# The call lists of all engines laid out anew, with TensorE's calls grouped by array use

**Profiler page.** How to read it: one execution, slowest core, us unless ns; L and a number is a source line. 1 busy time by engine, 2 the same in 40 slices (tenths; PEclk the granted TensorE clock), 3 DMA queues, 4 the chain that set the end, 5 groups by cost and what they waited for, 6 DMA issues and landing times.

```text
span 181.7 us, 4393 instructions; the slowest of 8 cores (178.6 to 181.7 us)
## 1 busy us (share of the span) xinstructions
PE 172.5 (95%) x1148; PEld 119.2 (66%) x1148; DVE 155.2 (85%) x496; ACT 140.6 (77%) x402; POOL 121.2 (67%) x219
## 2 busy tenths in 40 slices
PE   4859999999999999999999999999999999999984
PEld 4635566555656766557558565666576888789964
DVE  0575899999999989999999999999996469999930
ACT  2086999999989999999999999969978563413050
POOL 3202353959899999898997999969899953316000
PEclk9996999999999999999999999999999999999999
DMA  5966300656845868574747677666764100000012
GB/s 127 203 142 145 98 5 0 179 164 170 227 133 127 219 181 236 130 205 120 206 107 205 189 212 191 186 154 170 220 187 110 32 0 2 0 4 19 10 29 61
DMA packets 21000, 23.20 MB, mean 128 GB/s; under 512 B 10360, under 2 KB 15056, under 8 KB 20976
## 3 DMA queue, kind: packets, MB, share of 16 engines
q1 hardware_dynamic: 15216, 14.82, 30.9%
q0 software_dynamic: 2880, 7.18, 14.8%
q10 hardware_dynamic: 2880, 0.92, 2.2%
HBM read 3.24 MB, written 0.52 MB: 21 GB/s over the span
## 4 chain that ended last, share of the span: by engine, by line
PE 48%; issue 12%; DVE 9%; POOL 5%; ACT 2%; DVEq 1%; POOLq 0%; ACTq 0%
PE bank L359 9%; PE bank L325 9%; PE bank L475 5%; PE bank L301 5%; DVE sc L875 4%; PE bank L461 3%; POOL sc L586 3%; PE bank L428 3%; PE bank L430 3%; POOL pT L219 2%; PE bank L280 2%; DVE w_in L898 2%; PE bank L335 2%; PE bank L282 2%; PE bank L281 2%
## 5 line engine op out<-in xcount | busy, mean ns | idle before, releaser
L666 ACT ACTIVATE sc<-sc,negmax 128x384 f32<-128x384 f32 (+3 forms) x128 | 70.3, 556 | 1.4 <-DVE negmax L875 1.3
L586 POOL TENSOR_SCALAR sc<-sc,rinv 128x384 f32<-128x384 f32 (+1 forms) x96 | 51.1, 546 | 9.6 <-DVE rinv L885 8.7
L875 DVE CUSTOM_DVE_ANT_0 sc<-bank,mask 128x384 f32<-128x384 f32 (+3 forms) x128 | 55.6, 478 | 1.9 <-PE bank L325 1.8
L325 PE MATMUL bank<-k_sb,q_sb 64*128 64x128 f32 (+3 forms) x256 | 41.4, 452 | 0.2 <-DVE negmax L875 0.2
L359 PE MATMUL bank<-pT,v 128*64 128x384 f32 (+2 forms) x248 | 35.4, 406 | 0.0
L325 PEld LDWEIGHTS bank<-k_sb,q_sb 64*128 64x128 f32 x256 | 21.6, 188 | 14.9 <-issue 9.7
L219 POOL DMA_DIRECT2D pT<-squares x48 | 24.7, 518 | 4.5 <-issue 2.5
L219 POOL DMA_DIRECT2D pT<-w_in x42 | 21.7, 519 | 5.0 <-DVE w_in L898 2.9
L666 ACT ACTIVATION_READ_ACCUMULATOR sc<-sc,negmax 128x1 f32 x128 | 24.8, 194 | 0.0
L359 PEld LDWEIGHTS bank<-pT,v 128*64 128x64 f32 x248 | 15.9, 136 | 13.4 <-issue 10.5
L898 DVE STREAM_TRANSPOSE squares<-sc 128x1024 f32<-128x1024 f32 (+1 forms) x23 | 23.4, 1042 | 1.2 <-POOL sc L586 0.4
(11 more groups left out here) (129 smaller groups left out, 294.2 us busy)
## 6 DMA issues: line engine op xcount, KB each, us to landing
pT<-squares SPq DMA_DIRECT2D x70, 80.0 KB, 2.6
pT<-w_in SPq DMA_DIRECT2D x70, 80.0 KB, 2.4
pT<-squares POOLq DMA_DIRECT2D x42, 80.0 KB, 2.6
pT<-w_in POOLq DMA_DIRECT2D x42, 80.0 KB, 2.5
w_in<-in_L_attn_Ks SPq DMA_DIRECT2D x2, 256.0 KB, 7.6
wo_sb<-in_L_attn_O SPq DMA_DIRECT2D x1, 512.0 KB, 6.7
out_x<-y_out SPq DMA_DIRECT2D x4, 128.0 KB, 2.0
pT<-squares SPq DMA_DIRECT2D x10, 48.0 KB, 2.1
```

The lines of the kernel that those rows point to most:

```text
L325: last = nc.tensor.matmul(to[a][:, at:at + m], q_sb[rows, hs % 2, P * i:P * i + P], k_sb[rows, hs % 2, 0:m], start=True, stop=True)
L586: last = nc.gpsimd.tensor_scalar(p, p, rinv[:, h % 2, a, i:i + 1], 1.0, ALU.mult, ALU.mult)
L666: last = nc.scalar.activation(p, p, ACT.Exp, scale=-1.0, bias=negmax[:, he % 2, a, i:i + 1], accum_out=rsum[:, he % 2, a, i:i + 1])
L875: last = nc.vector.tensor_tensor_reduce(out=sc[:, h % 2, a, AT[i]:AT[i] + m], in0=bank_at[f"S{c}{a}", h][:, at:at + m], in1=mask[:, SEQ - ...
```

**Timings so far.**

- time, median of 3: 183.7 us (183.59 to 184.68)
- span of the profiled core: 181.7 us (cores: 178.6 to 181.7)
- that execution's clock of TensorE, mean: 0.991
- TensorE matmul busy: 172.5 us (95%)
- VectorE busy: 155.2 us (85%)
- ScalarE busy: 140.6 us (77%)
- GpSimd busy: 121.2 us (67%)
- one piece of `row_max` (L875), mean: 478 ns, and 82 ns to read its sum
- one piece of `exp` (L666), mean: 556 ns, and 194 ns to read its sum

**Reference program.**

```python
x = x + attention(layernorm(x))      # 16 heads of 64, x is (16, 512, 128), causal softmax, biases
x = x + ffn(layernorm(x))
def ffn(x):                          # fp4_linear rounds both x and w, block by block, then multiplies
    gate = fp4_linear(x, w_gate)     # w_gate, w_up (352, 128), w_down (128, 352)
    y = fp4_linear(x, w_up)
    return fp4_linear(silu(gate) * y, w_down)
```

**Patch.** The calls of the lists of TensorE, GpSimd, ScalarE and VectorE stand in a new order; SyncE's list reads the same. The functions are as before. `warm_end` is called with 53 transposes in all in place of 83. Counted from the two lists, TensorE goes from one use of its array (whole, row halves, column halves) to another 54 times in place of 61. The diff, cut to the beginning and end of TensorE's list, and to the beginnings of the others:

```diff
-            warm(20); x_turn(0); warm(7); biases(); project(0, 1); project(0, 0); project(1, 1); project(1, 0)
-            scores(0, 1); vproj(0); scores(0, 0); scores(0, 2); vproj(1); project(2, 0); scores(1, 0); x_turn(1)
-            project(2, 1); vproj(2); scores(1, 2); scores(1, 1); vproj(3); vproj(4); vproj(5); vproj(6); scores(2, 0)
-            scores(2, 1); project(3, 0); vproj(7); vproj(8); project(3, 1); scores(2, 2); project(4, 1); scores(3, 0)
-            scores(3, 1); scores(3, 2); vproj(9); project(4, 0); project(5, 0); values(0); scores(4, 1); scores(4, 2)
...
-            values_late(15); oproj_late(14); oproj_late(15); gate_up(1, 1); hq_turn(0); xq_turn(2); warm_end(5)
-            gate_up(2, 0); gate_up(2, 1); warm_end(30); xq_turn(3); warm_end(7); gate_up(3, 0); gate_up(3, 1); down(0)
-            hq_turn(1); warm_end(5); warm_end(26); down(1); hq_turn(2); down(2); hq_turn(3); down(3); warm_end(5)
-            warm_end(5)
+            warm(20); x_turn(0); warm(7); biases(); project(0, 0); project(1, 0); project(0, 1); project(1, 1)
+            scores(0, 1); scores(0, 2); scores(1, 2); scores(0, 0); scores(1, 0); scores(1, 1); project(2, 1)
+            vproj(0); project(3, 1); vproj(1); vproj(2); project(2, 0); vproj(3); vproj(4); vproj(5); vproj(6)
+            scores(2, 2); scores(2, 1); x_turn(1); scores(2, 0); project(3, 0); vproj(7); project(4, 1); vproj(8)
+            project(4, 0); vproj(9); scores(3, 0); scores(3, 1); scores(3, 2); scores(4, 1); values(0); project(5, 1)
...
+            gate_up(1, 0); values_late(14); values_late(15); oproj_late(14); oproj_late(15); gate_up(1, 1)
+            warm_end(18); xq_turn(2); warm_end(3); gate_up(2, 0); gate_up(2, 1); warm_end(4); hq_turn(0); warm_end(2)
+            xq_turn(3); warm_end(3); gate_up(3, 0); gate_up(3, 1); warm_end(8); hq_turn(1); down(0); down(1)
+            warm_end(11); hq_turn(2); down(2); warm_end(4); hq_turn(3); down(3)
...
-            load_first(); keep_high(1, 0); take_x(0); keep_high(0, 0); keep_high(2, 0); take_biases(); keep_high(2, 1)
-            keys(0); queries(0); keep_high(0, 1); keep_high(1, 1); queries(1); keys(1); take_v(0); exp(0, 1, 0)
+            load_first(); keep_high(0, 0); take_x(0); take_biases(); keep_high(1, 0); queries(0); keep_high(2, 0)
+            queries(1); keys(0); keep_high(1, 1); keep_high(2, 1); keys(1); keep_high(0, 1); exp(0, 1, 0)
+            exp(0, 1, 1); exp(0, 2, 0); exp(0, 2, 1); exp(1, 2, 0); exp(0, 0, 0); exp(0, 0, 1); exp(1, 2, 1)
+            exp(1, 0, 0); normalise(0, 2); keys(2); take_v(0); keys(3); queries(2); take_v(1); take_v(2); take_v(3)
...
-            x_stat(0); x_var(0); x_norm(0); keep_low(1, 0); x_low(0); keep_low(0, 0); keep_low(2, 0); x_stat(1)
-            keep_low(2, 1); keep_low(1, 1); x_var(1); row_max(0, 1, 0); row_max(0, 1, 1); row_max(0, 0, 0)
+            x_stat(0); x_var(0); x_norm(0); keep_low(0, 0); x_low(0); keep_low(1, 0); x_stat(1); keep_low(2, 0)
+            x_var(1); keep_low(1, 1); row_max(0, 1, 0); row_max(0, 1, 1); row_max(0, 2, 0); row_max(0, 2, 1)
+            row_max(1, 2, 0); row_max(0, 0, 0); row_max(1, 2, 1); row_max(0, 0, 1); row_max(1, 0, 1)
+            row_max(1, 0, 0); keep_low(2, 1); row_max(1, 1, 1); invert(0, 1); invert(0, 0); invert(0, 2)
+            row_max(1, 1, 0); x_norm(1); wf1(); turn(0, 1); turn(0, 2); turn(0, 0); invert(1, 2); row_max(2, 2, 0)
```

More of the change, by code:

```diff
@@ new lines, in _ @@
+            scores(0, 1); scores(0, 2); scores(1, 2); scores(0, 0); scores(1, 0); scores(1, 1); project(2, 1)
+            vproj(0); project(3, 1); vproj(1); vproj(2); project(2, 0); vproj(3); vproj(4); vproj(5); vproj(6)
+            scores(2, 2); scores(2, 1); x_turn(1); scores(2, 0); project(3, 0); vproj(7); project(4, 1); vproj(8)
+            project(4, 0); vproj(9); scores(3, 0); scores(3, 1); scores(3, 2); scores(4, 1); values(0); project(5, 1)
+            project(5, 0); project(6, 0); scores(4, 0); scores(4, 2); scores(5, 0); oproj(0); vproj(10)
@@ new lines, in _ @@
+            project(6, 1); values(1); scores(5, 1); scores(5, 2); scores(6, 1); vproj(11); oproj(1); project(7, 1)
+            values(2); scores(6, 0); scores(6, 2); project(8, 1); project(7, 0); oproj(2); values(3); scores(7, 2)
+            scores(7, 0); scores(7, 1); project(8, 0); oproj(3); vproj(12); vproj(13); project(9, 1); values(4)
+            scores(8, 1); scores(8, 2); scores(8, 0); oproj(4); project(9, 0); project(10, 0); values(5)
+            scores(9, 0); scores(9, 1); scores(9, 2); project(10, 1); oproj(5); project(11, 1); scores(10, 1)
@@ new lines, in _ @@
+            scores(10, 2); scores(10, 0); values(6); project(11, 0); project(12, 1); values(7); scores(11, 1)
+            scores(11, 0); oproj(6); oproj(7); project(12, 0); vproj(14); vproj(15); scores(11, 2); scores(12, 2)
+            scores(12, 0); scores(12, 1); values(8); project(13, 1); project(14, 1); project(13, 0); values(9)
+            scores(13, 2); scores(13, 0); scores(13, 1); project(14, 0); project(15, 0); oproj(8); values(10)
+            scores(14, 1); scores(14, 2); project(15, 1); oproj(9); oproj(10); values(11); scores(15, 2)
@@ new lines, in _ @@
+            scores(15, 1); ffn_weights(); oproj(11); scores(14, 0); scores(15, 0); xq_turn(0); values(12)
+            gate_up(0, 0); gate_up(0, 1); values(13); turn_on_pe(15, 1, 1); oproj(12); turn_on_pe(15, 1, 0)
+            turn_on_pe(15, 2, 0); turn_on_pe(14, 0, 1); oproj(13); turn_on_pe(15, 2, 1); values(14); values(15)
+            oproj(14); oproj(15); turn_on_pe(14, 0, 0); xq_turn(1); turn_on_pe(15, 0, 0); turn_on_pe(15, 0, 1)
+            gate_up(1, 0); values_late(14); values_late(15); oproj_late(14); oproj_late(15); gate_up(1, 1)
@@ L646, in _ @@
[L646 to L650, removed]
+            x_root(0); x_root(1); normalise(0, 1); normalise(0, 0); res_bias(0); res_bias(1); move(0, 0); move(0, 2)
@@ new lines, in _ @@
+            move(0, 1); move(0, 3); normalise(1, 0); move(0, 4); normalise(1, 1); move(0, 5); move(1, 4)
+            normalise(2, 1); move(1, 1); move(1, 5); move(1, 3); normalise(2, 0); move(1, 2); move(1, 0)
+            normalise(3, 0); move(2, 2); normalise(3, 1); move(2, 1); move(2, 3); move(2, 4); move(2, 0); move(2, 5)
+            move(3, 3); move(3, 4); normalise(4, 1); move(3, 5); move(3, 1); move(3, 2); normalise(4, 0); move(3, 0)
+            wf4(); move(4, 3); normalise(5, 1); normalise(5, 0); move(4, 1); move(4, 2); move(4, 4); move(4, 5)
@@ new lines, in _ @@
+            move(4, 0); move(5, 3); move(5, 4); normalise(6, 1); normalise(6, 0); move(5, 2); move(5, 1); move(5, 0)
+            move(5, 5); move(6, 0); move(6, 4); move(6, 2); move(6, 3); normalise(7, 0); normalise(7, 1); move(6, 1)
+            move(6, 5); move(7, 3); move(7, 0); move(7, 5); normalise(8, 1); move(7, 2); normalise(8, 0); move(7, 4)
+            move(7, 1); wf9(); normalise(9, 1); normalise(9, 0); move(8, 2); move(8, 5); move(8, 4); move(8, 3)
+            move(8, 0); move(8, 1); move(9, 4); move(9, 0); move(9, 5); move(9, 2); move(9, 1); move(9, 3)
@@ new lines, in _ @@
+            normalise(10, 0); normalise(10, 1); normalise(11, 1); move(10, 0); move(10, 3); move(10, 2)
+            normalise(11, 0); move(10, 1); move(10, 5); f_root(0); move(10, 4); f_root(1); move(11, 3); move(11, 5)
+            move(11, 1); normalise(12, 1); normalise(12, 0); move(11, 2); move(11, 0); move(11, 4); normalise(13, 1)
+            move(12, 3); move(12, 5); xq_unit(0); normalise(13, 0); move(12, 1); move(12, 0); move(12, 4)
+            move(12, 2); normalise(14, 1); move(13, 5); move(13, 3); move(13, 2); move(13, 4); move(13, 0)
@@ L652, in _ @@
+            move(13, 1); move(14, 1); move(14, 2); move(14, 4); move(14, 3); move(14, 0); normalise(15, 1)
+            move(14, 5); normalise(14, 0); xq_unit(1); hq_unit(0); normalise(15, 0); xq_set(1); f_root(2); xq_unit(2)
+            xq_sign(2); f_root(3); xq_set(2); hq_sign(0); xq_sign(3); xq_unit(3); hq_set(0); xq_set(3); hq_set(1)
+            hq_unit(2)
         @block.scalar
@@ new lines, in _ @@
+            take_v(4); take_v(5); take_v(6); exp(1, 0, 1); take_x(1); exp(1, 1, 0); exp(1, 1, 1); exp(2, 1, 0)
+            keys(4); queries(3); take_v(7); queries(4); take_v(8); take_v(9); normalise(1, 2); exp(2, 1, 1)
+            exp(2, 0, 0); exp(2, 0, 1); exp(3, 0, 0); exp(2, 2, 0); take_z(0); exp(3, 0, 1); exp(2, 2, 1); queries(5)
+            keys(5); normalise(2, 2); queries(6); exp(3, 1, 0); exp(3, 1, 1); exp(3, 2, 0); exp(3, 2, 1); keys(6)
+            exp(4, 1, 0); take_v(10); normalise(3, 2); take_z(1); exp(4, 1, 1); exp(4, 2, 0); exp(4, 0, 0)
@@ new lines, in _ @@
+            exp(4, 2, 1); exp(4, 0, 1); keys(7); take_v(11); normalise(4, 2); exp(5, 2, 0); exp(5, 2, 1); take_z(2)
+            exp(5, 1, 0); exp(5, 1, 1); exp(5, 0, 0); exp(5, 0, 1); normalise(5, 2); queries(7); keys(8); take_z(3)
```

(91 more changed lines are left out.)

54 lines of the change are left out of this document (1 added, 53 removed).

**Outcome.** The edit cost 3.6% of the run time.

The changed kernel takes 190.23 us where the kernel before takes 183.74 us: 1.036 times as long, 95% interval 1.030 to 1.042. It is slower by 6.5 us; the prediction was 183.3 us. Medians here are over all executions of a kernel and ratios over the fast ones alone; in some executions the cores of one die show a lower granted clock and take longer, and leaving those out moves no median by more than 0.9 us.

What follows compares the result with a forecast made beforehand. TensorE was taken to bound the kernel through attention, VectorE's rounding chain after it. The terms gave 183.7 - 0.7 + 1.0 - 0.5 = 183.5 us, likeliest 183.3 us, range 181.2 to 185.4 us.

Steps and rivals of the forecast that it cites:

- TensorE as the bound of attention: First scores to end of attention: TensorE bounds the kernel, busy 107.4 of the 108 us between 40 and 148 us.
- So only gaps can change: Whole kernel: no instruction leaves the bounding work except 30 unread transposes, which lie in waits, so only gaps can change.
- the new layout of the middle: Middle of the kernel: it can only use small gaps; likeliest time put at 183.3 us against the terms' sum of 183.5.
- The changeovers: TensorE's grouping by array use: a changeover costs about 0.1 us; seven fewer give 0.7 us back, nearly all on the path.
- The start: Six calls of scores in a row, ring of seven banks: TensorE stalls 2 to 3 us, counted as 1 us slower.
- The end: Duo 2's rounded-block turn, held by duo 1's down projection: doing that earlier gives back about 0.5 of 0.8 us.
- The strongest way to the other side: Start's stall lost in full, and fewer unread transposes leave TensorE idle until its clock falls: about 186 us.

**Why the prediction was wrong.**

**The main cause.** The new order costs 5.1 us in attention (110.9 us from the first `values` call to the second residual sum, where it was 105.8). TensorE stands idle there for 4.5 us in place of 0.6, and waits for row maxima of VectorE, which waits for normalised scores of GpSimd, which waits for VectorE. The loss hangs on how loaded GpSimd is: when its normalising was cut from 52 to about 26 us of busy time, under both orders, attention took 105.5 against 104.4 us, and 4.0 of the 5.1 us were gone, though TensorE's list, its runs of scores and its ring of banks were as in the changed kernel. How much of the 4.0 us is waiting in queues isn't separated: VectorE's busy time in attention rose by 3.3 us with the new order (98.1 to 101.4) and by 2.0 us with the cut (97.5 to 99.5), so up to 1.3 us can be its instructions taking less time beside GpSimd's. Nor was VectorE or ScalarE lightened in the same way, so it is not shown that only GpSimd's load matters. The second cause is the rounding stretch after attention, 30.1 in place of 27.1 us; with the last part of the lists put back it took 28.0 us, and with the last third back 27.1 us. Two things went the other way: the start was 1.4 us shorter, though not clearly by the new order, and the last steps 0.2 us.

**TensorE as the bound of attention: half right.** It was read from TensorE being busy for 107.4 of 108 us. It was true that any idle time of TensorE there would count. But GpSimd was busy for 98.6 of these 108 us, ScalarE and VectorE for 100, and the prediction took no term for them. Cutting GpSimd's work made even the old order 1% faster, 182.56 us, though TensorE had shown nearly no idle time. The Trainium skill, "Trainium Kernel Development and Optimization", section "Performance Expectations", calls matmul busy time a bad metric for how close a kernel is to the chip's limit, because matmuls are pipelined. This case agrees: 107.4 busy of 108 us left room for 1.4 us in attention.

**"So only gaps can change": right, but only small gains were looked for.** This is the step that failed. The prediction granted the new layout of the middle "only small gaps" and put no loss there. The middle came out 5.1 us longer. Four queues at over 90% that hand work round in a loop have room on the side of loss, and the waits show it: in the changed kernel GpSimd's transfers wait 5.7 us for VectorE in place of 1.0, VectorE waits 3.2 us for GpSimd's normalised scores in place of 0.4, and TensorE 2.8 us for row maxima in place of 0.4. The rounding stretch after the middle had no term for a loss either, and came out 3.0 us longer.

**The changeovers: the size held, the gain did not arrive.** Seven fewer changes of the array's use were to give 0.7 us. The price of about 0.1 us was right for going over to the scores (the way back was not read): also in the changed kernel a matmul of scores starts 0.32 us after the last of a `vproj` (27.04 and 27.36 us), others 0.23 us apart. The Trainium skill, "TensorEngine Tiling (Array Packing)", section "Key Properties", says that a change of tiling mode drains the engine, which agrees with this wider spacing. But no run shows the 0.7 us. TensorE gained 3.9 us of idle time in attention at the same time, and also with GpSimd's work cut, 54 changeovers against 61 left attention 1.1 us longer.

**The start: the stall did not come.** Six calls of scores in a row were to stall TensorE for 2 to 3 us and to cost 1 us. They ran through without a stall, and the first `values` came 1.4 us earlier by the median of the cores:

```profile
15.01 5.13 PE L325 MATMUL bank<-k_sb,q_sb 64*128 64x384 f32 x32 [0.23 <-ACT k_sb L701]
20.07 0.50 PE L280 MATMUL bank<-x_hi,wk_hi 128*128 128x512 f32 x1
```

The size of the row maxima was off. One was put at 0.56 us per piece, instruction and reading of the sum added up, but these overlap: VectorE started pieces of 384 and 128 columns 0.49 and 0.21 us apart, 0.7 us for both, so banks came free sooner. The 1.4 us, though, go with the clock at least as much as with the order. Six of the eight cores of the kernel before had a mean granted clock of 0.57 to 0.81 from 12 to 16 us, after TensorE had been partly idle up to 12 us, and came to the first `values` at 40.1 to 41.5 us; its other two, with 1.00 there, came at 38.6 and 39.8 us. Seven cores of the changed kernel had 1.00 and came at 38.7 to 39.8 us. At the same clock no clear gain is left, and the same start took 40.5 us in the kernel whose last part was put back. So the term was put at 1.0 us of loss and came out at none; what of the 1.4 us is the order's stays open, as the early calls also stand in another order and can have a part in where the clock fell.

**The end: right place, wrong balance.** The down projection of the duo before did hold the turn of a ready block, and in the new order the last turn starts 0.48 us after its block in place of 0.67; that gave 0.2 us, not 0.5. Against it stand 3.0 us that were not seen, so this term was put at 0.5 us of gain and came out at 2.8 us of loss. In the old order GpSimd's last normalising was over at 142.3 us and the first duo's last rounding step at 148.1 us, about when the second residual sum was done. In the new one the second duo's chain and that step came later, GpSimd normalised until 150.3 us, and the step ran in the middle of VectorE's chain:

```profile
163.24 1.46 DVE L1009 TENSOR_SCALAR xq_e<-xq_y 128x256 int32<-128x256 int32 x1 [0.50 <-POOL xq_y L237]
...
163.16 1.38 POOL L266 TENSOR_TENSOR hq<-hq_y,hq_scale 128x704 f32<-128x704 f32 x1
```

The same VectorE instruction takes 0.29 us otherwise. It ended 0.16 us after GpSimd's instruction, which had begun first. Over the whole stretch VectorE's busy time rose from 25.8 to 27.6 us for the same work, and its idle time from 1.4 to 2.5 us; together they are the 3 us. The Trainium skill, "SBUF — State Buffer", section "SBUF: two separate sides", describes a pair of ports that VectorE and GpSimd share: against a VectorE instruction in a 2-port mode or with two inputs in SBUF, whoever starts first holds the pair for the whole instruction while the other fully blocks. The rows agree with that in their times; the mode of this VectorE instruction, which has one input, is not in them.

**The strongest way to the other side: right in sign, wrong in mechanism.** It was a stall at the start and a fallen clock. Neither made the loss: the start lost nothing, and the mean clock of the changed kernel's cores was 0.989 to 1.000 in the profiled execution, where it was 0.991 to 1.000 before.

**What stays open.** Which single calls cost the attention stretch its 5.1 us wasn't found. Putting one engine's list back made things far worse (222.6 us for GpSimd's, 260.2 us for most of TensorE's), and lists spliced at pair 8 or pair 11 lost several us at the seam. Long blocks in GpSimd's queue are not enough to explain it: around pair 10 the changed kernel has six transfers and then ten multiplications in a row (3.6 and 5.0 us) where the kernel before had shorter pieces, but some 20 us earlier the kernel before has ten multiplications in a row too (5.0 us), and TensorE waited for nothing around them. With the seam at pair 8, behind the new start, the kernel took 189.2 us, which fits a loss that stems from the start's long run of scores as long as GpSimd is fully loaded; no run put the old start before the new middle. The remaining 1.1 us wasn't pursued.

**What to carry to other kernels.**

When several engines are over 90% busy in one stretch, a new order of all their calls is judged by the loop in which they hand work round, not by the busiest engine alone, and a loss is to be counted as likely as a gain. To find what such a change costs, lighten one engine under both orders and compare the distances, stretch by stretch, since putting one engine's list back breaks the match of the lists; lighten a second engine as well to learn whether the first is special. Before a gain at the start is put down to the order, compare cores with the same granted clock. Steps of VectorE and GpSimd on the path should not be laid side by side only because both engines are free: one VectorE step took 1.46 us beside a GpSimd instruction and 0.29 us otherwise.

**What the runs showed that was not expected.**

- One engine's list exchanged for the other version, with exactly the same instructions on every engine, cost 20% (222.55 and 221.93 us, in either direction) and 40% (260.21 us). In their profiled executions TensorE's mean granted clock was also lower, 0.87 to 0.97, and TensorE stood idle more.
- A seam between two orders costs time by itself: with the new order up to pair 11 and the old one behind it, the stretch from `values(8)` to `values(12)` took 33.9 us, where it took 27.3 us in the new order throughout and 28.6 in the old.
- In the kernel before and the changed one the attention and rounding stretches are the same within 1 us on all eight cores; in the kernel before nearly all that differs among cores (spans 178.6 to 181.7 us) arises before the first `values` call.
- Under the old lists a GpSimd multiplication of the softmax took 274 ns at 16 columns, and 363, 587 and 689 ns at 128, 384 and 512 columns. A straight line through these four leaves an estimated 260 ns that do not depend on the width.
